# Quantising centred FFN rows instead of normalised ones, with 1/std folded into the product's scale

## The chip, the cores and the metric

One core of a Trainium2 chip runs the whole kernel. The time is the device time of one execution in microseconds, the median of several runs. The kernel before takes 215.09 us (three runs, 214.84 to 215.40).

## The reference

Eight sequences of 512 tokens with 128 features go through a block of FFN, attention and FFN. Each part takes the layer-normalised x and adds to x. The FFN is one int8 matrix product:

```python
def _layernorm(x, axis=-1, eps=1e-05):
    m = jnp.mean(x, axis=axis, keepdims=True)
    v = jnp.var(x, axis=axis, keepdims=True)
    return (x - m) / jnp.sqrt(v + eps)

def _absmax_scale(x, axes):
    amax = jnp.max(jnp.abs(x), axis=axes, keepdims=True)
    return jnp.maximum(amax, 1e-12) / INT8_MAX

def _L0_ffn_ref(lhs, rhs):
    lhs_scale = _absmax_scale(lhs, (2,))
    rhs_scale = _absmax_scale(rhs, (0,))
    q_lhs = jnp.clip(jnp.round(lhs / lhs_scale), -INT8_MAX, INT8_MAX).astype(jnp.int8)
    q_rhs = jnp.clip(jnp.round(rhs / rhs_scale), -INT8_MAX, INT8_MAX).astype(jnp.int8)
    acc = jax.lax.dot_general(q_lhs, q_rhs, (((2,), (0,)), ((), ())), preferred_element_type=jnp.int32)
    return acc.astype(jnp.float32) * lhs_scale * rhs_scale

x = x + 0.5 * _L0_ffn_ref(_layernorm(x), L0_ffn_rhs)
x = x + attention(_layernorm(x))      # 2 heads of 64, rotary angles on half of each head, softmax, output product
x = x + 0.5 * _L0_ffn_ref(_layernorm(x), L0_ffn_rhs)
```

## The kernel before

A sequence lies in SBUF as 4 tiles of 128 tokens by 128 features. Its work is cut into stages, and step s runs each stage for another sequence: A (first FFN) for sequence s + 3, L (layer norm ahead of attention) for s + 2, B (projections, rotary, operands) for s + 1, C (scores and values) for s, D (output product) for s - 1, E (second FFN) for s - 2. Steps -3 to 0 are written out as the start; steps 1 to 8 come from `step(s)` of each engine, of which 2, 3 and 4 are a hardware loop; the end (`last_ffn`) follows. So A runs up to step 4 and E from step 2 on, and both run in steps 2, 3 and 4. Every engine works in the order in which its `step` lists the work, and waits on semaphores.

The FFN part, by engine:

- VectorE: `statistics` (L679, bn_stats, bn_aggr, and var + eps into f_var), `shift` (L696, f_shift or a_shift = -mean / std, 4 elements per partition), `row_scales` (L752: f_amax = row maximum of |f_xn|; f_scale = max(f_amax, 1e-12) / 127; f_inv = 1 / f_scale; f_half = f_scale / 2), `quantise` (L766: f_xs = f_xn * f_inv for A's tiles, then for E's, and f_q = f_xs rounded to bf16 integers), `dequantise` (L799: f_y = product * f_half * rhs_scale). One call of `row_scales` serves A and E together: 4 or 8 elements per partition.
- GpSimd: `layernorm_rstd` (L368, rstd = f_var to the power of -0.5), the rotary products (L319 to L323), `low_part` (L325, q_lo and k_hl: what the fp32r rounding left), and the sums into X: `add_c_out` (L383), `add_e`, `add_a`.
- ACT: `normal_rows` (L473: f_xn or a_xn = x * rstd + shift), the exponentials, and the copies from PSUM.
- TensorE: `ffn_transpose` (L1063, f_q), `ffn_product_a` and `ffn_product_e`, beside all matmuls of attention.

VectorE's order in a step: row maxima of head 0 (with `normalise` of the sequence before), stats_a, add_bias twice, row maxima of head 1 with shift_a between, quantise, normalise, the sum of x2 (L848), stats_l, stats_e, shift_l, dequantise_a, shift_e, dequantise_e. GpSimd's: add_c_out, rstd_a, rotary, low_part twice, rstd_l, rstd_e, add_e, add_a. ACT's: xnT, oT with E's rows, the exponentials of head 0, A's rows, q_high and so on, f_qt, the operands, L's rows, V. In the start, rows of sequence 0 are made by VectorE itself (`rows`, L702), as are those of the last sequence in `last_ffn` (L778).

Of the kernel before, what the change touches and what calls it, by code (L numbers as in the profile page):

```python
# [22 lines left out]
def macaron_block(nc, x_d, wq_d, bq_d, wk_d, bk_d, wv_d, bv_d, wo_d, bo_d, freq_d, rhs_d, out_d):  # L23
# [29 lines left out]
    with ctx:  # L53
# [41 lines left out]
        half_pow = sb("half_pow", [P, 2 * NT])  # L95

# [23 lines left out]
        a_rstd = sb("a_rstd", [P, NT])  # L120
        a_shift = sb("a_shift", [P, NT])
# [229 lines left out]
        def _(pool):  # L351
# [39 lines left out]
            def step(s):  # L391
# [219 lines left out]
        def _(dve):  # L611
# [28 lines left out]
            def ffn_weight_back():  # L640
# [8 lines left out]
                const(v.tensor_copy(rhs_scale[:, :], M2[:, 0:E]))  # L649
# [606 lines left out]
```

## Time and profile before

| | |
|---|---|
| median of the runs | 215.09 us |
| span of the profiled execution | 213.1 us |
| TensorE busy | 188.3 us (88%) |
| VectorE busy | 175.8 us (82%), 546 instructions |
| ACT busy | 132.8 us (62%) |
| GpSimd busy | 113.6 us (53%), 145 instructions |
| chain that ended last | PE 56%; DVE 25%; issue 8%; ACT 3%; DMA 3% |
| granted TensorE clock | 0.996 of full speed |

The span runs from the first instruction to the last of the one execution that was profiled; the run time has about 2 us more around it. PE is TensorE, PEld its weight loads, DVE VectorE, POOL GpSimd. "Chain" follows the work that ended last back from the end, at each point to what released it.

### The profile page before, as it was taken

The page shows a single profiled execution, that of the slowest core. Times are in us where ns is not written, and L with a number is a line of the kernel's source. Part 1 is how long each engine was busy: PE and PEld are TensorE (multiplying, and loading weights), DVE is VectorE, ACT ScalarE, POOL GpSimd, SP SyncE. Part 2 cuts the span into 40 slices and gives each one's busy share as a digit, 9 for nine tenths or more (in the row PEclk, how much of TensorE's full clock was granted, in tenths as well). Part 3 has the DMA queues.
Part 4 walks back from the last instruction along what each step waited for, and adds up shares of the span by engine and source line. Part 5 has one row for each costly group of instructions (what it writes and reads, how often), then busy time and mean ns, then how long its engine had stood idle before and what let it go on. Part 6 is the DMA issues. An engine that isn't in the chain of part 4 may idle for free.

```text
span 213.1 us, 4626 instructions
## 1 busy us (share of the span) xinstructions
PE 188.3 (88%) x1476; PEld 169.1 (79%) x1476; DVE 175.8 (82%) x546; ACT 132.8 (62%) x256; POOL 113.6 (53%) x145
## 2 busy tenths in 40 slices
PE   0285987998999999999999999999999999999751
PEld 0184975988988989897989788979898999898650
DVE  4988889997889898999899989987778866467894
ACT  2034677776577868776978687866777673564301
POOL 5177644691496639338943794386566643001241
PEclk9999999999999999999999999999999999999998
DMA  3523311001100200021002100210021003000111
GB/s 105 88 98 104 96 34 22 0 5 28 25 3 0 49 3 0 0 54 49 0 0 49 49 0 0 48 50 5 0 49 52 0 2 98 3 0 3 49 49 49
DMA packets 5184, 7.02 MB, mean 33 GB/s; under 512 B 944, under 2 KB 2224, under 8 KB 5168
## 3 DMA queue, kind: packets, MB, share of 16 engines
q1 hardware_dynamic: 5168, 6.82, 12.1%
q8 instruction: 9, 0.15, 0.3%
q14 instruction: 7, 0.06, 0.1%
HBM read 2.62 MB, written 2.10 MB: 22 GB/s over the span
## 4 chain that ended last, share of the span: by engine, by line
PE 56%; DVE 25%; issue 8%; ACT 3%; DMA 3%; SPq 2%; POOL 2%; DVEq 1%; ACTq 0%; POOLq 0%
PE ST L985 10%; PE M L992 8%; PE OB L985 7%; PE SM L940 6%; PE ST L972 5%; PE ST L973 5%; DVE f_amax L758 3%; DMA X<-in_L_attn_x 3%; DVE f_xs L771 2%; DVE f_y L805 2%; PE M L1056 2%; DVE f_scale L760 2%; PE SM L1014 2%; DVE f_stats L686 2%; PE M L1110 2%
## 5 line engine op out<-in xcount | busy, mean ns | idle before, releaser
L663 DVE TENSOR_REDUCE q_lo<-SM 128x1 fp32r<-128x512 f32 x64 | 42.7, 686 | 10.0 <-PE SM L940 9.6
L456 ACT ACTIVATE PT<-ST 128x512 f32<-128x512 f32 x64 | 34.7, 594 | 12.7 <-PE ST L973 12.6
L372 POOL TENSOR_TENSOR f_rstd<-f_var,half_pow 128x4 f32<-128x4 f32 x16 | 16.5, 1033 | 38.3 <-DVE f_var L694 38.3
L985 PE MATMUL ST<-V,PT 128*128 128x66 f32 (+1 forms) x256 | 32.2, 275 | 0.5 <-ACT PT L456 0.5
L985 PEld LDWEIGHTS OB<-V,PT 128*128 128x128 f32 x256 | 31.2, 192 | 1.8 <-issue 0.6
L985 PE MATMUL OB<-V,PT 128*128 128x66 f32 (+1 forms) x256 | 32.4, 274 | 0.0
L985 PEld LDWEIGHTS ST<-V,PT 128*128 128x128 f32 x256 | 30.9, 191 | 1.0 <-ACT PT L456 0.6
L940 PE MATMUL SM<-AK,AQ 128*128 128x512 f32 x64 | 28.9, 459 | 1.0 <-DVE q_lo L663 0.9
L992 PE MATMUL M<-w_qkv,xnT 128*128 128x128 f32 x192 | 27.9, 282 | 0.7 <-ACT xnT L497 0.7
L972 PE MATMUL ST<-AQ,AK 128*128 128x512 f32 x64 | 27.6, 432 | 0.0
L992 PEld LDWEIGHTS M<-w_qkv,xnT 128*128 128x128 f32 x192 | 24.4, 191 | 1.5 <-ACT xnT L497 1.1
L973 PE MATMUL ST<-BQ,BK 65*128 65x512 f32 x64 | 25.3, 396 | 0.0
L479 ACT ACTIVATE f_xn<-X,f_shift,f_rstd 128x128 f32<-128x128 f32 (+1 forms) x56 | 23.4, 484 | 2.9 <-DVE f_shift L700 2.9
L372 POOL TENSOR_TENSOR a_rstd<-a_var,half_pow 128x4 f32<-128x4 f32 x8 | 8.1, 1017 | 27.5 <-DVE a_var L694 27.5
L805 DVE SCALAR_TENSOR_TENSOR f_y<-M,f_half,rhs_scale 128x128 f32<-128x128 f32 x60 | 17.0, 344 | 0.0
L466 ACT ACTIVATE AQ<-SM 128x512 fp32r<-128x512 f32 x16 | 9.6, 597 | 9.6 <-PE SM L1004 9.6
L686 DVE BATCH_NORM_STATS2 f_stats<-X 128x6 f32<-128x128 f32 (+1 forms) x64 | 13.9, 280 | 2.0 <-DMA X<-in_L_attn_x 1.4
L940 PEld LDWEIGHTS SM<-AK,AQ 128*128 128x128 f32 x64 | 12.0, 190 | 3.5 <-DVE q_lo L663 2.5
L462 ACT ACTIVATE BQ<-M 65x512 fp32r<-65x512 f32 x16 | 9.5, 592 | 7.5 <-PE M L953 7.1
L972 PEld LDWEIGHTS ST<-AQ,AK 128*128 128x128 f32 x64 | 12.1, 190 | 1.6
L973 PEld LDWEIGHTS ST<-BQ,BK 65*128 65x128 f32 x64 | 12.2, 190 | 1.5
L347 POOL TENSOR_TENSOR X<-f_y,X 128x512 f32<-128x512 f32 (+1 forms) x7 | 8.9, 1274 | 8.3 <-DVE f_y L805 8.3
(134 smaller groups left out, 397.1 us busy)
## 6 DMA issues: line engine op xcount, KB each, us to landing
X<-in_L_attn_x SPq DMA_DIRECT2D x8, 256.0 KB, 2.6
BK<-AK SPq DMA_DIRECT2D x16, 128.0 KB, 2.2
out<-X SPq DMA_DIRECT2D x7, 256.0 KB, 2.0
out<-X SPq DMA_DIRECT2D x2, 128.0 KB, 1.8
rhs_sb<-in_L_ffn_rhs SPq DMA_DIRECT2D x1, 64.0 KB, 2.4
w_qkv<-in_L_attn_Wq SPq DMA_DIRECT2D x1, 64.0 KB, 2.1
w_qkv<-in_L_attn_Wk SPq DMA_DIRECT2D x1, 64.0 KB, 2.1
w_qkv<-in_L_attn_Wv SPq DMA_DIRECT2D x1, 64.0 KB, 1.9
```

Source lines behind the costliest of these rows:

```text
L372: g.tensor_tensor(rstd[:, n0:n1], var[:, n0:n1], half_pow[:, n0:n1], ALU.pow).then_inc(rstd_ok, 1)
L456: a.activation(PT[h][:, kt, :], ST[kt % 2][:, :], ACT.Exp, scale=SCALE).then_inc(exp_ok[h], 1)
L466: a.activation(AQ[h][:, :], SM[0][:, :], ACT.Copy).then_inc(aq_ok[h], 1)
L479: last = a.activation(xn[:, o + t:o + t + 1, :], tile_of(b, t), ACT.Identity, bias=sh[:, o + t:o + t + 1], scale=rstd[:, o + t:o + t + 1])
L663: v.tensor_reduce(q_lo[:, h, qt, HD:HD + 1], SM[qt % 2][:, :], AX.X, ALU.max, negate=True).then_inc(max_ok[h], 1)
L686: last = v.bn_stats(st[:, o + t, :], tile_of(b, t))
L805: last = v.scalar_tensor_tensor(f_y[:, o + t, :], bank[:, t * E:(t + 1) * E], f_half[:, o + t:o + t + 1], rhs_scale[:, :], ALU.mult, ALU.mult)
L940: t_.matmul(SM[qt % 2][:, :], AQ[h][:, qt * P:(qt + 1) * P], AK[h][:, :], start=True, stop=True).then_inc(sm_ps[h], 1)
L972: t_.matmul(ST[kt % 2][:, :], AK[h][:, kt * P:(kt + 1) * P], AQ[h][:, :], start=True, stop=False)
L973: t_.matmul(ST[kt % 2][:, :], BK[h][:, kt * P:(kt + 1) * P], BQ[h][:, :], start=False, stop=True).then_inc(st_ps[h], 1)
L985: last = t_.matmul(OB[h][:, qt * VW:(qt + 1) * VW], PT[h][:, kt, qt * P:(qt + 1) * P], V[:, bass.ds(b * NT + kt, 1), h, :].rearrange("p t ...
L992: last = t_.matmul(bank[:, t * E:(t + 1) * E], xnT[:, t * P:(t + 1) * P], w_qkv[:, i, :], start=True, stop=True)
```

## The change

The FFN rows are no longer normalised before they are quantised. f_xn becomes mean - x, which needs no std, and since the row's scale divides out, the quantised integers are those of (x - mean) against its own row maximum. The std comes back only in the way from product to f_y: f_back = f_amax * rstd, a new product on GpSimd (`way_back`), takes the place of f_half, and the constant 0.5 / 127 goes into rhs_scale. f_scale and f_half are removed: f_inv is the reciprocal of f_amax itself, the factor -127 goes into f_xs (now a scalar_tensor_tensor), and the floor of the maximum is a 129th column of f_xn that holds a constant. All three shifts leave VectorE; a_shift is made by GpSimd from a_negm = -mean and a_rstd, the f_shifts are not needed. GpSimd so gets f_back per round and a_negm and a_shift per L. In GpSimd's order way_back stands behind the two low_parts; in the start, rstd_a(-1) moves behind low_part, and way_back(-1) stands ahead of add_c_out(-1). The rows in `last_ffn` and of the first sequence wait for the mean and not for rstd.

```diff
+AMAX_FLOOR = 1e-12 * math.sqrt(1e-5)
...
-        f_xn = sb("f_xn", [P, 2 * NT, E])
+        f_xn = sb("f_xn", [P, 2 * NT, E + 1])
...
+            g.memset(f_xn[:, :, E:E + 1], AMAX_FLOOR).then_inc(floor_ok, 1)
+            g.memset(neg_one[:, :], -1.0).then_inc(floor_ok, 1)
...
             def rstd_a(s):
-                layernorm_rstd(f_rstd, f_var, 0, NT, fa_var_ok, fa_rstd_ok, f_xn_a, cnt("A", s))
+                after(pool, (True, f_back_ok, rounds(s) - 1))
+                layernorm_rstd(f_rstd, f_var, 0, NT, fa_var_ok, fa_rstd_ok, cnt("A", s))
 
             def rstd_l(s):
-                layernorm_rstd(a_rstd, a_var, 0, NT, a_var_ok, a_rstd_ok, a_xn_ok, cnt("L", s))
+
+                first = isinstance(s, int) and s == -2
+                if not first:
+                    pool.wait_ge(floor_ok, 2)
+                    pool.wait_ge(a_var_ok, cnt("L", s))
+                    g.tensor_tensor(a_negm[:, :], a_mv[:, :, 0], neg_one[:, 0:NT], ALU.mult).then_inc(a_negm_ok, 1)
+                after(pool, (True, a_xn_ok, cnt("L", s) - 1))
+                layernorm_rstd(a_rstd, a_var, 0, NT, a_var_ok, a_rstd_ok, cnt("L", s))
+                if not first:
+                    pool.wait_ge(a_negm_ok, cnt("L", s) - 1)
+                    pool.wait_ge(a_rstd_ok, cnt("L", s))
+                    g.tensor_tensor(a_shift[:, :], a_negm[:, :], a_rstd[:, :], ALU.mult).then_inc(a_shift_ok, 1)
...
+            def way_back(s):
+
+                lo, hi = slots(s)
+                if runs("A", s):
+                    pool.wait_ge(fa_rstd_ok, cnt("A", s))
+                if runs("E", s):
+                    pool.wait_ge(fe_rstd_ok, cnt("E", s))
+                pool.wait_ge(f_amax_ok, rounds(s))
+                after(pool, (True, f_y_a, prev("A", s)))
+                after(pool, (runs("E", s - 1), f_y_e, prev("E", s)))
+                g.tensor_tensor(f_back[:, lo:hi], f_amax[:, lo:hi], f_rstd[:, lo:hi], ALU.mult).then_inc(f_back_ok, 1)
...
                     low_part(pool, g, s, 0)
                     low_part(pool, g, s, 1)
+                way_back(s)
                 if runs("L", s):
                     rstd_l(s)
...
             rotate(pool, g, -1, 0)
+            way_back(-2)
+            low_part(pool, g, -1, 0)
             rstd_a(-1)
-            low_part(pool, g, -1, 0)
             rstd_l(-1)
+            way_back(-1)
             add_c_out(-1)
...
-                    last = a.activation(xn[:, o + t:o + t + 1, :], tile_of(b, t), ACT.Identity, bias=sh[:, o + t:o + t + 1],
-                                        scale=rstd[:, o + t:o + t + 1])
+                    last = a.activation(f_xn[:, o + t:o + t + 1, 0:E], tile_of(b, t), ACT.Identity, bias=f_mv[:, o + t, 0:1], scale=-1.0)
...
-                const(v.tensor_copy(rhs_scale[:, :], M2[:, 0:E]))
+                const(v.tensor_scalar(rhs_scale[:, :], M2[:, 0:E], 0.5, 1.0 / INT8_MAX, ALU.mult, ALU.mult))
...
-                v.tensor_scalar(f_scale[:, lo:hi], f_amax[:, lo:hi], 1e-12, 1.0 / INT8_MAX, ALU.max, ALU.mult).then_inc(f_scale_ok, 1)
-                dve.wait_ge(f_scale_ok, rounds(s))
-                v.reciprocal(f_inv[:, lo:hi], f_scale[:, lo:hi]).then_inc(f_inv_ok, 1)
-                v.tensor_scalar(f_half[:, lo:hi], f_scale[:, lo:hi], 0.5, None, ALU.mult).then_inc(f_half_ok, 1)
+                v.reciprocal(f_inv[:, lo:hi], f_amax[:, lo:hi]).then_inc(f_inv_ok, 1)
                 dve.wait_ge(f_inv_ok, rounds(s))
...
-                    last = v.tensor_tensor(f_xs[:, o:o + NT, :], f_xn[:, o:o + NT, :],
-                                           f_inv[:, o:o + NT].unsqueeze(2).broadcast_to([P, NT, E]), ALU.mult)
+                    last = v.scalar_tensor_tensor(f_xs[:, o:o + NT, :], f_xn[:, o:o + NT, 0:E], -INT8_MAX,
+                                                  f_inv[:, o:o + NT].unsqueeze(2).broadcast_to([P, NT, E]), ALU.mult, ALU.mult)
...
-                rows(f_xn, s - 2, f_mv, f_rstd, NT, fe_rstd_ok, f_xn_e, cnt("E", s))
+                centred_rows(s - 2, NT, (fe_mv_ok, cnt("E", s)), f_xn_e)
...
                 dve.wait_ge(*mm)
-
+                dve.wait_ge(f_back_ok, rounds(s))
...
-                if runs("A", s):
-                    shift_a(s)
...
-                if runs("L", s):
-                    shift_l(s)
...
-                if runs("D", s) and not (isinstance(s, int) and s == LAST - 1):
-                    shift_e(s)
```

## Rows read from the trace of the kernel before

**Rows 1.** Stages of steps 3, 5: length; busy PE, PEld, DVE, ACT, POOL; clock, DMA

```profile
97.20:118.80 21.60, 21.12 (x168) 18.84 (x168) 19.94 (x61) 16.54 (x33) 13.84 (x17) 1.00 0.09 24
...
140.20:160.30 20.10, 20.07 (x161) 18.45 (x162) 15.54 (x46) 14.09 (x29) 13.86 (x17) 1.00 0.10 27
```

**Rows 2.** Timelines, DVE and POOL, step 3: start, us, instruction, idle before

```profile
103.50 1.37 DVE L663 TENSOR_REDUCE q_lo<-SM 128x1 fp32r<-128x512 f32 x2 [0.36 <-PE SM L940]
105.44 1.22 DVE L758 TENSOR_REDUCE f_amax<-f_xn 128x8 f32<-128x1024 f32 x1 [0.57 <-ACT f_xn L479]
106.69 1.04 DVE L760 TENSOR_SCALAR f_scale<-f_amax 128x8 f32<-128x8 f32 x1
107.77 0.20 DVE L762 RECIPROCAL f_inv<-f_scale 128x8 f32<-128x8 f32 x1
107.89 1.08 DVE L763 TENSOR_SCALAR f_half<-f_scale 128x8 f32<-128x8 f32 x1
108.89 1.28 DVE L771 TENSOR_TENSOR f_xs<-f_xn,f_inv 128x512 f32<-128x512 f32 x2
110.20 0.69 DVE L776 TENSOR_SCALAR f_q<-f_xs 128x1024 bf16<-128x1024 f32 x1
...
114.91 0.16 DVE L700 SCALAR_TENSOR_TENSOR a_shift<-a_mv,a_rstd 128x4 f32<-128x4 f32 x1
...
116.21 0.16 DVE L700 SCALAR_TENSOR_TENSOR f_shift<-f_mv,f_rstd 128x4 f32<-128x4 f32 x1
...
106.43 1.27 POOL L333 TENSOR_TENSOR q_lo<-qk,q_hi 128x512 fp32r<-128x512 f32 x1 [0.17 <-ACT q_hi L503]
107.67 1.27 POOL L337 TENSOR_TENSOR k_hl<-qk,k_hl 128x512 fp32r<-128x512 f32 x1
113.59 1.02 POOL L372 TENSOR_TENSOR a_rstd<-a_var,half_pow 128x4 f32<-128x4 f32 x1 [4.65 <-DVE a_var L694]
```

**Rows 3.** The same timelines in step 1

```profile
64.80 1.71 DVE L771 TENSOR_TENSOR f_xs<-f_xn,f_inv 128x512 f32<-128x512 f32 x1
66.55 1.39 DVE L776 TENSOR_SCALAR f_q<-f_xs 128x512 bf16<-128x512 f32 x1
...
64.66 1.31 POOL L333 TENSOR_TENSOR q_lo<-qk,q_hi 128x512 fp32r<-128x512 f32 x1 [0.22 <-ACT q_hi L503]
65.92 1.72 POOL L337 TENSOR_TENSOR k_hl<-qk,k_hl 128x512 fp32r<-128x512 f32 x1
```

**Rows 4.** Timelines of DVE and PE in step 0

```profile
48.23 0.43 DVE L776 TENSOR_SCALAR f_q<-f_xs 128x512 bf16<-128x512 f32 x1
...
48.71 0.40 PE L1069 MATMUL M<-ident_b,f_q 128*128 128x128 bf16 x4 [0.97 <-DVE f_q L776]
```

**Rows 5.** Timeline of DVE in the start

```profile
11.55 0.87 DVE L686 BATCH_NORM_STATS2 f_stats<-X 128x6 f32<-128x128 f32 x4 [0.52 <-DMA X<-in_L_attn_x]
...
32.05 0.86 DVE L700 SCALAR_TENSOR_TENSOR a_shift<-a_mv,a_rstd 128x4 f32<-128x4 f32 x1
...
36.95 0.43 DVE L776 TENSOR_SCALAR f_q<-f_xs 128x512 bf16<-128x512 f32 x1
```

**Rows 6.** Timelines of DVE and POOL in step 8 and the end

```profile
200.40 0.80 DVE L843 TENSOR_TENSOR X<-M,X 128x256 f32<-128x256 f32 x2
...
203.87 2.03 DVE L707 TENSOR_SCALAR f_xn<-X,f_mv,f_rstd 128x128 f32<-128x128 f32 x4 [0.17 <-POOL f_rstd L372]
...
206.66 0.17 DVE L760 TENSOR_SCALAR f_scale<-f_amax 128x4 f32<-128x4 f32 x1
...
203.78 1.27 POOL L347 TENSOR_TENSOR X<-f_y,X 128x512 f32<-128x512 f32 x1
```

**Rows 7.** Groups by line and shape: busy us, mean ns, idle before

```profile
L805 DVE SCALAR_TENSOR_TENSOR f_y<-M,f_half,rhs_scale 128x128 f32<-128x128 f32 x60 | 17.0, 344 | 0.0
...
L425 POOL TENSOR_TENSOR trig<-sines 128x64 f32<-128x64 f32 x1 | 0.3, 321 | 0.0
...
L657 DVE TENSOR_TENSOR c_out<-M,bo_row 128x128 f32<-128x128 f32 x1 | 0.3, 292 | 0.0
```

More of the change, by code:

```diff
@@ L104, in macaron_block @@
         f_rstd = sb("f_rstd", [P, 2 * NT])
-        f_xn = sb("f_xn", [P, 2 * NT, E])
-        f_shift = sb("f_shift", [P, 2 * NT])
+        f_xn = sb("f_xn", [P, 2 * NT, E + 1])
         f_amax = sb("f_amax", [P, 2 * NT])
-        f_scale = sb("f_scale", [P, 2 * NT])
-        f_half = sb("f_half", [P, 2 * NT])
+        f_back = sb("f_back", [P, 2 * NT])
         f_inv = sb("f_inv", [P, 2 * NT])
@@ L412, in _ @@
             rstd_a(-3)
+            way_back(-3)
             pool.wait_ge(ld_w3, 16 * 8)
@@ L484, in rows_a, with rows_e @@
             def rows_a(s):
-                normal_rows(s + 3, f_xn, f_shift, f_rstd, 0, (fa_shift_ok, cnt("A", s) - 1), f_xn_a, (f_xs_ok, rounds(s) - 1))
+                centred_rows(s + 3, 0, (fa_mv_ok, cnt("A", s)), f_xn_a, (f_xs_ok, rounds(s) - 1), range(NT))
+            def rows_e(s, tiles):
+                centred_rows(s - 2, NT, (fe_mv_ok, cnt("E", s)), f_xn_e, (f_xs_ok, rounds(s) - 1), tiles)
             def rows_l(s):
-                normal_rows(s + 2, a_xn, a_shift, a_rstd, 0, (a_shift_ok, cnt("L", s) - 1), a_xn_ok, (a_xnTp, prev("L", s)))
-            def rows_e(s, tiles):
-                normal_rows(s - 2, f_xn, f_shift, f_rstd, NT, (fe_shift_ok, cnt("E", s)), f_xn_e, (f_xs_ok, rounds(s) - 1), tiles)
+                act.wait_ge(a_shift_ok, cnt("L", s) - 1)
+                after(act, (True, a_xnTp, prev("L", s)))
+                for t in range(NT):
+                    last = a.activation(a_xn[:, t:t + 1, :], tile_of(s + 2, t), ACT.Identity, bias=a_shift[:, t:t + 1],
+                                        scale=a_rstd[:, t:t + 1])
+                last.then_inc(a_xn_ok, 1)
             def copy_xnT(s):
@@ L778, in last_ffn @@
             def last_ffn(s):
[L780 to L781 removed]
+                xn, xs, q, y = (buf[:, NT:2 * NT, 0:E] for buf in (f_xn, f_xs, f_q, f_y))
+                centred_rows(s - 2, NT, (fe_mv_ok, cnt("E", s)), f_xn_e)
                 row_scales(s)
                 for j in range(2):
[L784 to L785 removed]
+                    v.scalar_tensor_tensor(half(xs, j), half(xn, j), -INT8_MAX, half(f_inv[:, NT:2 * NT], j).unsqueeze(2).broadcast_to([P, NT // 2, E]),
+                                           ALU.mult, ALU.mult).then_inc(half_xs[j], 1)
                     dve.wait_ge(half_xs[j], 1)
@@ L792, in last_ffn @@
                         i = NT + j * NT // 2 + t
-                        last = v.scalar_tensor_tensor(f_y[:, i, :], HALF_Y[j][:, t * E:(t + 1) * E], f_half[:, i:i + 1],
+                        last = v.scalar_tensor_tensor(f_y[:, i, :], HALF_Y[j][:, t * E:(t + 1) * E], f_back[:, i:i + 1],
                                                       rhs_scale[:, :], ALU.mult, ALU.mult)
@@ L868, in _ @@
             ffn_weight()
-            rows(f_xn, -3 + 3, f_mv, f_rstd, 0, fa_rstd_ok, f_xn_a, cnt("A", -3))
+            centred_rows(0, 0, (fa_mv_ok, cnt("A", -3)), f_xn_a)
             quantise(-3)
@@ L875, in _ @@
             stats_l(-2)
-            shift_a(-2)
             rotary_angles()
             output_constant()
-            rows(a_xn, -2 + 2, a_mv, a_rstd, 0, a_rstd_ok, a_xn_ok, cnt("L", -2))
+            first_rows_l(-2)
             quantise(-2)
```

60 lines of the change are left out of this document (29 added, 31 removed).

## The prediction

> **What bounds the kernel now.** I read the chain of waits first. It gives TensorE 56% and VectorE 25% of the span (the table of the profile has the line), so neither engine is the whole answer, and the next question is where each one rules. The table by stage answers it: the step from 97.2 us takes 21.6 us with VectorE busy for 19.94 of them, the one from 140.2 us takes 20.1 us with TensorE busy for 20.07 [rows 1]. The first row stands for three of its kind, steps 2, 3 and 4, which carry both FFNs (slots 0 to 7 of the quantiser) and last 21.4 to 21.6 us; the second for four, steps 1, 5, 6 and 7, which carry one and last 20.0 to 20.1. A step with two FFNs has eight more small matmuls, an estimate of 0.45 us, so TensorE alone would need 20.5 us. Some 1.1 us of each of the three steps is VectorE's, and no more than 3.3 us can be won there. In steps 1, 5, 6 and 7 a saving on VectorE is worth nothing.
>
> Third, the timelines of VectorE and GpSimd side by side in step 3 [rows 2]. f_scale has 8 elements per partition and takes 1.05 us; it ends at 107.73, when GpSimd's q_lo, begun at 106.43, ends (107.70). f_half takes 1.08 us and ends at 108.97, with GpSimd's k_hl (108.94). Unblocked, f_scale (of 4 elements) takes 0.17 us [rows 6]. So the two instructions are not dear: they wait for GpSimd. The question is whether what comes next waits just as well.
>
> **The removed scale operations.** Step 1 answers that [rows 3]. There f_xs, a product of two SBUF operands of which a pair takes 1.28 us in step 3 (0.69 for one, the next begun 0.1 before its end) [rows 2], took 1.71: it ended at 66.51, 0.54 us after q_lo's end (65.97). GpSimd's k_hl then took 1.72 us in place of 1.27 and ended at 67.64, and f_q, 0.43 us unblocked [rows 4], took 1.39 and ended 0.30 us after it. The two engines alternate, one instruction each. I put step 3 through this pattern. f_amax ends at 106.66. Without f_scale, f_inv (0.20) runs to 106.89 and f_xs asks at 106.92, with q_lo running to 107.70; the first f_xs ends at 107.70 + 0.54 = 108.24, k_hl at 107.70 + 1.67 = 109.37, the second f_xs at 109.37 + 0.54 = 109.91, and f_q (0.69, perhaps 0.1 behind GpSimd's new f_back) at 110.7. If both f_xs go ahead of k_hl, it ends near 110.1 and f_q 0.56 later, again 110.7. Before, f_q ended at 110.89 [rows 2]. Of 2.1 us of "scale operations" the step gets back **0.2**.
>
> What the row shows is a stall that moves from the 2-port f_scale to a two-input f_xs. The Trainium skill (SBUF — State Buffer, "Who interferes with whom") says just this: a VectorE instruction with two SBUF inputs contends with a GpSimd instruction that reads SBUF, as one in a 2-port mode does. By that rule the saving per step is the 0.2 us above; if f_xs were free of it, 110.89 - (106.92 + 1.28 + 0.69) = 2.0 us would be free on VectorE. The rule speaks against the change, and by 1.71 against 0.69 us the trace agrees.
>
> **The removed shifts.** Behind f_q, a_shift and the second f_shift go, 0.16 us each, of which some 0.04 overlap a neighbour; the second also stands up against the power on GpSimd [rows 2]. I take 0.15 for each. The f_shift earlier in the step stands ahead of a reduction at 103.50 that waits 0.36 us for TensorE [rows 2]: nothing. Together 0.2 + 0.15 + 0.15 = 0.5 us per step, all on the round trip f_amax, f_q, f_y, row maxima, transposes, scores, exponentials, f_xn, f_amax. Three steps give **1.5 us**; 21.1 us is still above TensorE's 20.5.
>
> **What GpSimd gets.** Three small products per step: f_back, a_negm, a_shift. The nearest rows are 0.32 us for 64 elements [rows 7] and 1.27 for 512 [rows 2], so 2.1 ns per element and 0.19 us for 4; bounds 0 and 0.32. f_back stands behind k_hl, where GpSimd is idle for 4.65 us until a_var comes [rows 2]; queued behind it are a_rstd, f_rstd and the residual sums, all of which wait for later VectorE work. Nothing, as long as that gap is there; without it each costs its 0.2 us. With a_negm ahead of the power and a_shift behind it, a_shift is ready at 113.59 + 0.15 + 1.02 + 0.25 = 115.0, where VectorE's was ready at 115.07 [rows 2]: nothing, and with 0.32 each 0.2 us later for ACT, whose a_xn nobody awaits in these steps. The waits added on VectorE (for f_back, f_xn and rstd) are for things long done. ACT's centred rows may start earlier, but they stand in its order behind the exponentials: nothing. The 129th column costs 8 elements, 8 ns.
>
> **f_xs in its new form.** A scalar_tensor_tensor of two SBUF operands with 512 elements isn't in the trace. f_y, that form on 128 elements from PSUM, takes 344 ns, the plain sum c_out of the same size 292 [rows 7]. The 52 ns are per instruction or per element (0.4 ns, so 0.2 us for 512). Bounds 0 and +0.2 us, nothing excludes a few ns below zero. I take 0.05, already within the rounding above, because the form on 4 elements (a_shift) takes 0.16 us, like f_scale's 0.17 [rows 2, 6].
>
> **The start.** Up to 11.5 us VectorE is waiting for the second block's load [rows 5], so the shorter first round gives nothing. At 32.05 a_shift waits for GpSimd's sum, 0.86 us [rows 5]; without it the row maxima end 0.75 us sooner. But GpSimd's add_c_out(-1), which ran there, now stands behind way_back(-1), that is behind f_amax of the next round. From f_amax's end, GpSimd has f_back from 0.08 to 0.27 and asks with the sum at about 0.23; VectorE asks with f_xs at 0.25. If f_xs is first, only f_q waits for one sum and ends at 37.05. If GpSimd is first, f_xs and f_q each wait for one of two sums and f_q ends at 38.05. Before it was 37.38 [rows 5]. Carried through step 0, where f_scale and f_half go as in step 3 (f_q at 48.3 in place of 48.66, and TensorE stood idle for 0.97 us for it [rows 4]), the first gives -0.7 us at that transpose, the second +0.25. The race is undecided on 0.02 us; I take the middle, **0.2 us** gained.
>
> **The end.** Unblocked, f_scale costs f_xs 0.20 us and f_half nothing, for it runs beside f_inv. In step 8 the sum into X at 200.40 follows f_q directly [rows 6], but must then await the product: 0.15 of the 0.20. The last rows no longer wait for the power, yet at 203.87 the first of them waits 1 us for GpSimd's add_e, begun at 203.78 [rows 6]. Now that row asks near 203.65, goes first, and the other three wait for add_e: end at 205.75 in place of 205.90, 0.15. Then f_scale's 0.20. Sum **0.5 us**. Bounds: 0.3 if add_e still wins, 1.4 if all four rows go ahead of it.
>
> **Sum.** 0.2 + 1.5 + 0.5 = 2.2 us of the 213.1 us span. The median of the runs, 215.09, lies 2.0 us above the span, for what lies around it, and that doesn't change: 215.09 - 2.2 = **212.9 us**.
>
> **Rivals.**
> (a) *The stalls go altogether.* f_xs would have to pass q_lo. Then TensorE becomes the bound: 3.3 us in steps 2 to 4, 0.97 in step 0 and 0.5 at the end, 4.8 in all: 210.3 us. Against it stands f_xs with 1.71 us [rows 3]. Chance 0.08.
> (b) *f_xs is dearer by 0.2 us.* Two in each of three steps are 1.2 us, one each in the start, step 0 and the end 0.6 more: 212.9 + 1.8 = 214.7 us. For it speak the 344 against 292 ns [rows 7]. Chance 0.14.
> (c) *The shifts were covered.* If TensorE or ACT holds the round trip of steps 2 to 4 once VectorE gives, only the start and the end remain: 214.4 us. VectorE's 19.94 of 21.6 us speaks against it [rows 1]. Chance 0.11.
> (d) *Slower: the new f_xs runs at half the rate of the plain product.* 512 elements more cycles are about 0.5 us each; eight to nine lie on the path (six in steps 2 to 4, one each in start, step 0 and end): 4.8 us against 2.2, 217.7 us. The kernel is slower from a price of 0.25 us on. f_y speaks against it: at half rate it would take some 292 + 133 = 425 ns, not 344 [rows 7]. Chance 0.08.
> (e) *It doesn't do what it says*: the eight-element operations vanish but f_back on GpSimd lands between VectorE's two f_xs and f_q and takes the 0.2 back; the steps give 0.3 each: 213.5 us, within the forecast's case.
>
> The forecast, with either end of the race, 0.57; 0.02 is left for slower in ways not seen. From 211.3 (the end's 1.4 and the race won) to 214.8 (above b) lie 0.57 + 0.14 + 0.11 = 0.82. A measurement can tell about 0.3%, 0.65 us, from no change. Faster by more than that: forecast, (a), half of (c) and a little of (b), 0.75. Same: the rest of (b) and (c), 0.15. Slower 0.10.
>
> **What would show it.** In the changed kernel's timeline of steps 2 to 4: f_xs of about 1.3 us and another one blocked by q_lo and k_hl, f_q ending some 4.0 us after f_amax's end (now 4.2), stage lengths of 21.1 us. f_xs of 0.7 each with f_q 2.2 us after it would mean (a); an unblocked f_xs of 0.9 (b), of 1.2 (d). In the start: which of f_xs and the sum with c_out comes first. At the end: one row ahead of add_e. The prediction is wrong if stage lengths stay at 21.6.

## The result and the profile after

| | before | after |
|---|---|---|
| median of the runs | 215.25 us (4 runs, 214.84 to 217.35) | **213.41 us** (4 runs, 212.31 to 214.25) |
| span of the profiled execution | 213.1 us | 212.5 us |
| steps 2, 3, 4 | 21.55, 21.60, 21.48 us | 21.11, 21.08, 20.98 us |
| granted TensorE clock in the profiled execution | 0.996 | 0.973 |
| VectorE | 175.8 us, 546 instructions | 170.2 us, 499 instructions |
| GpSimd | 113.6 us, 145 instructions | 122.8 us, 174 instructions |

The ratio of the times is 0.9875, with a 95% interval of 0.9829 to 0.9921: faster, by 1.8 us. (Before has one run more here than in the section above, of 217.35 us.) The steps of this table and of all that follow are the distance between the starts of the same projection matmuls (M<-w_qkv,xnT x8) in two steps, as 98.81 and 119.88 us in step 3 here.

The stages (length; busy PE, PEld, DVE, ACT, POOL; clock, DMA), of which the last three answer to [rows 1], and two lines of the page, the clock in 40 slices and the ACT lines of the groups (busy, mean ns, idle before):

```profile
20.00:26.30 6.30, 5.61 (x30) 5.09 (x29) 4.38 (x16) 2.68 (x4) 3.52 (x7) 0.50 0.37 95
...
98.10:119.20 21.10, 20.78 (x169) 18.87 (x170) 19.66 (x56) 15.80 (x33) 15.24 (x20) 1.00 0.09 25
119.20:140.20 21.00, 20.90 (x170) 19.08 (x171) 19.64 (x56) 15.79 (x33) 15.15 (x20) 1.00 0.09 25
140.20:160.20 20.00, 20.00 (x162) 18.34 (x161) 15.11 (x42) 13.71 (x29) 14.78 (x19) 1.00 0.14 41
```

```profile
PEclk9998599999999999999999999999999999999995
```

```profile
L513 ACT ACTIVATE f_xn<-X,f_mv 128x128 f32<-128x128 f32 x32 | 10.3, 394 | 0.6 <-DVE f_mv L729 0.6
...
L527 ACT ACTIVATE a_xn<-X,a_shift,a_rstd 128x128 f32<-128x128 f32 x16 | 6.6, 486 | 0.0
```

The two-FFN steps are 0.5 us shorter each, 1.46 together; the one-FFN steps are what they were. VectorE lost 5.6 us of busy time, and GpSimd gained 9.2: its new products, and waits for VectorE, which count as busy. From 20.0 to 26.8 us the granted clock was at 0.50 of full, its 1.2 GHz level, which the profile of before shows only behind its last matmuls; a group of eight projection matmuls took 2.08 us there instead of 1.16. That costs this execution 2.0 us: the transposes of a_xn begin at 19.60 us in both profiles, the first matmul of the row maxima (SM<-AK,AQ) at 30.93 before and at 32.94 after. The clock fell once more at 207.7 us, behind which the last matmuls run. So the two spans can't be compared as they are.

The timelines of VectorE and GpSimd in step 3 (start, us, instruction, idle before), which answer to [rows 2]:

```profile
105.79 1.23 DVE L794 TENSOR_REDUCE f_amax<-f_xn 128x8 f32<-128x1032 f32 x1 [0.20 <-ACT f_xn L513]
107.05 0.20 DVE L796 RECIPROCAL f_inv<-f_amax 128x8 f32<-128x8 f32 x1
107.29 3.36 DVE L804 SCALAR_TENSOR_TENSOR f_xs<-f_xn,f_inv 128x512 f32<-128x512 f32 x2
110.69 0.69 DVE L809 TENSOR_SCALAR f_q<-f_xs 128x1024 bf16<-128x1024 f32 x1
...
107.13 1.28 POOL L336 TENSOR_TENSOR q_lo<-qk,q_hi 128x512 fp32r<-128x512 f32 x1 [0.21 <-PE M L976]
108.38 1.73 POOL L340 TENSOR_TENSOR k_hl<-qk,k_hl 128x512 fp32r<-128x512 f32 x1
110.05 0.66 POOL L410 TENSOR_TENSOR f_back<-f_amax,f_rstd 128x8 f32<-128x8 f32 x1
```

The pair of f_xs, 1.28 us unblocked, takes 3.36, and k_hl 1.73 in place of 1.27: f_xs waits for q_lo, k_hl for the first f_xs, the second f_xs for k_hl. f_q ends 4.36 us after f_amax, where it was 4.23 before. So the removed operations did not shorten this stretch at all if it is read from f_amax. It has to be read from q_lo, the instruction that VectorE meets: q_lo's start to f_q's end is 4.46 us in [rows 2] and 4.25 here.

The start, which answers to [rows 5] and [rows 4]:

```profile
33.44 2.58 DVE L701 TENSOR_REDUCE q_lo<-SM 128x1 fp32r<-128x512 f32 x4 [1.82 <-PE SM L963]
35.93 0.68 DVE L794 TENSOR_REDUCE f_amax<-f_xn 128x4 f32<-128x516 f32 x1
36.65 0.18 DVE L796 RECIPROCAL f_inv<-f_amax 128x4 f32<-128x4 f32 x1
36.86 0.69 DVE L804 SCALAR_TENSOR_TENSOR f_xs<-f_xn,f_inv 128x512 f32<-128x512 f32 x1
37.59 1.40 DVE L809 TENSOR_SCALAR f_q<-f_xs 128x512 bf16<-128x512 f32 x1
...
36.75 0.20 POOL L410 TENSOR_TENSOR f_back<-f_amax,f_rstd 128x4 f32<-128x4 f32 x1 [3.48 <-issue]
36.90 3.21 POOL L417 TENSOR_TENSOR X<-X,c_out 128x512 f32<-128x512 f32 x2
```

VectorE won the race for f_xs by 0.04 us (36.86 against 36.90): f_xs runs unblocked, and f_q, between the two sums, takes 1.40 us instead of 0.43.

The end, which answers to [rows 6], with the four rows of f_xn one by one, and below them the same rows in the kernel before:

```profile
200.08 0.80 DVE L875 TENSOR_TENSOR X<-M,X 128x256 f32<-128x256 f32 x2 [0.24 <-PE M L1079]
...
203.33 0.28 DVE L748 TENSOR_SCALAR f_xn<-X,f_mv 128x128 f32<-128x128 f32 x1
203.52 1.32 DVE L748 TENSOR_SCALAR f_xn<-X,f_mv 128x128 f32<-128x128 f32 x1
204.76 0.47 DVE L748 TENSOR_SCALAR f_xn<-X,f_mv 128x128 f32<-128x128 f32 x2
205.27 0.69 DVE L794 TENSOR_REDUCE f_amax<-f_xn 128x4 f32<-128x516 f32 x1
205.99 0.18 DVE L796 RECIPROCAL f_inv<-f_amax 128x4 f32<-128x4 f32 x1
206.21 0.42 DVE L817 SCALAR_TENSOR_TENSOR f_xs<-f_xn,f_inv 128x256 f32<-128x256 f32 x1
...
203.49 1.27 POOL L350 TENSOR_TENSOR X<-f_y,X 128x512 f32<-128x512 f32 x1
```

```profile
203.87 1.26 DVE L707 TENSOR_SCALAR f_xn<-X,f_mv,f_rstd 128x128 f32<-128x128 f32 x1 [0.17 <-POOL f_rstd L372]
205.06 0.85 DVE L707 TENSOR_SCALAR f_xn<-X,f_mv,f_rstd 128x128 f32<-128x128 f32 x3
```

Before, the first row was the one that waited for GpSimd's add_e (here at 203.49, before at 203.78), and three followed it. Now one row has passed, the second waits, and two follow.

### The profile page after: what moved, and what is told of

It reads as the page before. It is cut to its first block, busy times and chain, and to the rows that moved or that the text cites. A ratio compares the mean times of both kernels' runs of the same rounds, so it can differ in the third digit from the quotient of the medians.

```text
span 212.5 us, 4644 instructions
## 1 busy us (share of the span) xinstructions
PE 190.2 (90%) x1476; PEld 171.9 (81%) x1476; DVE 170.2 (80%) x499; ACT 127.7 (60%) x256; POOL 122.8 (58%) x174
## 4 chain that ended last, share of the span: by engine, by line
PE 62%; DVE 21%; issue 7%; DMA 2%; SPq 2%; ACT 2%; DVEq 1%; POOL 0%; ACTq 0%
PE ST L1008 10%; PE M L1015 10%; PE OB L1008 9%; PE SM L963 6%; PE ST L995 5%; PE ST L996 5%; DVE f_y L839 3%; PE M L1079 3%; DVE f_xs L804 3%; DMA X<-in_L_attn_x 2%; DVE q_lo L701 2%; DVE f_amax L794 2%; PE M L1133 2%; PE SM L1037 2%; DVE f_stats L724 2%
## 5 line engine op out<-in xcount | busy, mean ns | idle before, releaser
L1015 PE MATMUL M<-w_qkv,xnT 128*128 128x128 f32 x192 | 30.2, 298 | 0.7 <-ACT xnT L535 0.7
L1015 PEld LDWEIGHTS M<-w_qkv,xnT 128*128 128x128 f32 x192 | 26.6, 207 | 1.6 <-ACT xnT L535 1.3
L513 ACT ACTIVATE f_xn<-X,f_mv 128x128 f32<-128x128 f32 (+1 forms) x56 | 18.3, 394 | 0.6 <-DVE f_mv L729 0.6
L839 DVE SCALAR_TENSOR_TENSOR f_y<-M,f_back,rhs_scale 128x128 f32<-128x128 f32 x60 | 16.6, 342 | 1.6 <-PE M L1107 1.0
L804 DVE SCALAR_TENSOR_TENSOR f_xs<-f_xn,f_inv 128x512 f32<-128x512 f32 x15 | 17.3, 1167 | 0.4
L410 POOL TENSOR_TENSOR f_back<-f_amax,f_rstd 128x4 f32<-128x4 f32 (+1 forms) x13 | 4.3, 331 | 18.9 <-DVE f_amax L794 15.4
L322 POOL TENSOR_TENSOR rope_c<-qk,cos 128x256 f32<-128x256 f32 x15 | 10.9, 730 | 5.6 <-DVE qk L783 5.5
```

The lines of the kernel that those rows point to most:

```text
L513: last = a.activation(f_xn[:, o + t:o + t + 1, 0:E], tile_of(b, t), ACT.Identity, bias=f_mv[:, o + t, 0:1], scale=-1.0)
L804: last = v.scalar_tensor_tensor(f_xs[:, o:o + NT, :], f_xn[:, o:o + NT, 0:E], -INT8_MAX, f_inv[:, o:o + NT].unsqueeze(2).broadcast_to([P, ...
L839: last = v.scalar_tensor_tensor(f_y[:, o + t, :], bank[:, t * E:(t + 1) * E], f_back[:, o + t:o + t + 1], rhs_scale[:, :], ALU.mult, ALU.mult)
L1015: last = t_.matmul(bank[:, t * E:(t + 1) * E], xnT[:, t * P:(t + 1) * P], w_qkv[:, i, :], start=True, stop=True)
```

## The experiments

My theory was that f_q is timed by GpSimd's queue (q_lo, k_hl), that the rest of a step's gain is the two shifts, and that the start and the end add what the prediction says. The rivals were ACT's shorter rows as the source of the gain, and rival (a): TensorE as the bound once the stalls are gone. Later two questions came up: what the fall of the clock hides, and a gap in the start. The first four kernels ran on one chip (before: 217.08 us there, 12 runs), the second four on another (before: 216.86, 17 runs), the last three on a third (217.4, 3 runs). Before itself is 1.6 to 2.2 us slower there than in the first measurement, at granted clocks of 0.974 to 0.993. Each ratio is to before on the same chip; no profile of before was kept there, so steps are compared with the first one.

**The changed kernel again.** No edit.

> The changed kernel once more, so that the others of this set stand beside it on one chip. Both theories: 2 us faster than before (1.5 to 2.8), steps 2 to 4 of about 21.1, 21.1 and 20.8 us. Its start has a stretch at half the TensorE clock in the profiled execution (20 to 27 us); whether that comes again is open.

Measured: 213.11 us (6 runs, 212.21 to 214.39), ratio 0.9832 (0.979 to 0.9875); steps 21.09, 21.08, 21.02. The steps repeat to 0.04 us. The medians lie 3.97 us apart, more than the 1.5 to 2.8 expected; before ran at clocks of 0.975 to 0.987 there and this kernel at 0.980 to 0.992, so part of it is the clock's. The clock fell here too, from about 21.5 to 25 us, behind a rest of TensorE of 3.06 us.

**ACT's rows at their old length.** ACT also waits once, at its start, for the tile that holds -1 (not shown).

```
-   last = a.activation(f_xn[...], tile_of(b, t), ACT.Identity, bias=f_mv[:, o + t, 0:1], scale=-1.0)
+   last = a.activation(f_xn[...], tile_of(b, t), ACT.Identity, bias=f_mv[:, o + t, 0:1], scale=neg_one[:, 0:1])
```

> The changed kernel, but ACT's centred rows take their factor -1 from a tile in SBUF, not as an immediate. In the changed kernel a row takes 394 ns, before it took 484. Theory 1 (ACT's shorter rows are a term of the gain, since f_amax waits for them): rows of 484 ns again, f_amax starts 0.37 us later in each of steps 2 to 4, and the kernel loses 3 x 0.37 = 1.1 us against the changed one. Theory 2 (f_q is timed by GpSimd's q_lo, which waits for TensorE, so that VectorE's head start ends in the wait of f_xs): the same rows, but steps 2 to 4 within 0.1 us of the changed kernel's, and within 0.3 us in all. A row that stays at 394 ns would mean that the missing second pointer wasn't the reason.

Measured: 213.51 us (6 runs, 212.99 to 214.69), ratio 0.9866 (0.9826 to 0.9905); steps 21.11, 21.11, 21.02. ACT's group by shape, and the two timelines in step 3:

```profile
L514 ACT ACTIVATE f_xn<-X,f_mv,neg_one 128x128 f32<-128x128 f32 x32 | 13.3, 486 | 0.6 <-DVE f_mv L730 0.6
```

```profile
105.29 1.23 DVE L795 TENSOR_REDUCE f_amax<-f_xn 128x8 f32<-128x1032 f32 x1 [0.57 <-ACT f_xn L514]
...
106.79 3.00 DVE L805 SCALAR_TENSOR_TENSOR f_xs<-f_xn,f_inv 128x512 f32<-128x512 f32 x2
109.82 0.69 DVE L810 TENSOR_SCALAR f_q<-f_xs 128x1024 bf16<-128x1024 f32 x1
...
106.28 1.28 POOL L336 TENSOR_TENSOR q_lo<-qk,q_hi 128x512 fp32r<-128x512 f32 x1 [0.23 <-ACT q_hi L542]
```

The rows take 486 ns again, f_amax waits 0.57 us for them instead of 0.20, and f_xs waits as much less (3.00 against 3.36). f_q ends 4.23 us after q_lo's start, as in the changed kernel (4.25), and the steps are as long. ACT's 0.37 us are worth nothing in the steps: whoever reaches GpSimd's queue earlier waits longer in it. The medians lie 0.40 us apart, a little more than the 0.3 expected, but the runs of the two overlap, and two of the six had a clock of 0.973 and 0.974.

**Only the scale operations removed from before.** The shifts, and the normalised rows, stay; the floor of 1e-12 is left out. The same is done in `last_ffn`, and f_y and rhs_scale take over the factors as in the change (not shown).

```
-   v.tensor_scalar(f_scale[...], f_amax[...], 1e-12, 1.0 / INT8_MAX, ALU.max, ALU.mult)
-   v.reciprocal(f_inv[...], f_scale[...])
-   v.tensor_scalar(f_half[...], f_scale[...], 0.5, None, ALU.mult)
+   v.reciprocal(f_inv[...], f_amax[...])
...
-   last = v.tensor_tensor(f_xs[...], f_xn[...], f_inv[...], ALU.mult)
+   last = v.scalar_tensor_tensor(f_xs[...], f_xn[...], INT8_MAX, f_inv[...], ALU.mult, ALU.mult)
```

> The kernel before with one part of the change: f_scale and f_half are gone, f_inv is the reciprocal of f_amax, 127 goes into f_xs as scalar_tensor_tensor and 0.5/127 into rhs_scale; rows, shifts and GpSimd's work stay as before. (The floor of 1e-12 on the row maximum is left out.) Theory 1 (the stall moves from f_scale and f_half to f_xs): in steps 2 to 4 the pair of f_xs takes 3.0 us or more in place of 1.28, f_q ends at most 0.3 us sooner after f_amax, these steps stay at 21.3 to 21.6 us, and the kernel gains 0.3 to 1.2 us, most of it in step 0 and at the end. Rival (the removed operations are what the change gained by): steps 2 to 4 at 21.1 us or less, the whole gain of about 2 us or more.

Measured: 214.45 us (7 runs, 213.97 to 215.27), ratio 0.9907 (0.9874 to 0.994); steps 21.41, 21.33, 21.25, that is 0.14, 0.27 and 0.23 shorter than before's. Step 3:

```profile
105.57 1.22 DVE L756 TENSOR_REDUCE f_amax<-f_xn 128x8 f32<-128x1024 f32 x1 [0.57 <-ACT f_xn L477]
...
107.06 3.01 DVE L766 SCALAR_TENSOR_TENSOR f_xs<-f_xn,f_inv 128x512 f32<-128x512 f32 x2
110.11 0.69 DVE L771 TENSOR_SCALAR f_q<-f_xs 128x1024 bf16<-128x1024 f32 x1
...
106.56 1.28 POOL L331 TENSOR_TENSOR q_lo<-qk,q_hi 128x512 fp32r<-128x512 f32 x1
107.80 1.73 POOL L335 TENSOR_TENSOR k_hl<-qk,k_hl 128x512 fp32r<-128x512 f32 x1
```

Here, with ACT's rows unchanged, f_q ends 4.01 us after f_amax and 4.24 after q_lo's start: the 4.0 of the prediction, and its 0.2 us per step. What is left of the changed kernel's gain, 0.30, 0.25 and 0.27 us, fits the two shifts, for which the prediction has 0.30; this is by difference, since no run takes out the shifts alone, but ACT's rows, the other candidate, are worth nothing (above). The total doesn't fit as well: 2.63 us below before where I expected 0.3 to 1.2, and that alone would speak for the rival. The steps, which ran at full clock in both profiles, decide against it with 0.64 us in all, and against the changed kernel on the same chip this one is 1.34 us slower. How much of the 2.63 us is the clock's (0.979 to 0.987 here, 0.975 to 0.987 in before) is not shown.

**GpSimd's two products behind f_q.** The changed kernel with low_part held until f_q is done, k_hl first and then q_lo, so that in the steps nothing on GpSimd meets the quantiser.

```
+   pool.wait_ge(f_q_ok, rounds(s))
+   low_part(pool, g, s, 1)
    low_part(pool, g, s, 0)
-   low_part(pool, g, s, 1)
```

> The changed kernel, but GpSimd makes k_hl and q_lo only when f_q of the step is done, so that f_xs and f_q find it silent. Theory 1 (GpSimd's reads are what f_xs waits for): the pair of f_xs takes 1.28 us, f_q ends 2.3 us after f_amax in place of 4.36, steps 2 to 4 fall to TensorE's 20.5 us, and the kernel is 1.5 to 2.8 us faster than the changed one (up to 0.9 of it in step 0). Rival (f_xs is slow by its form or by the 129 element stride of its input): f_xs stays above 1.5 us each and the kernel is no faster than the changed one. If k_hl, now later by 0.5 us, is late for TensorE's transposes, part of the gain is lost there, in step 0 above all.

Measured: 211.83 us (6 runs, 209.86 to 212.22), ratio 0.9759 (0.9714 to 0.9804); steps 20.63, 20.65, 20.55. Stages, and step 3:

```profile
97.30:118.00 20.70, 20.65 (x171) 18.87 (x170) 17.90 (x57) 15.67 (x33) 14.40 (x20) 1.00 0.09 25
```

```profile
104.14 1.23 DVE L795 TENSOR_REDUCE f_amax<-f_xn 128x8 f32<-128x1032 f32 x1 [0.20 <-ACT f_xn L514]
...
105.64 1.29 DVE L805 SCALAR_TENSOR_TENSOR f_xs<-f_xn,f_inv 128x512 f32<-128x512 f32 x2
106.97 0.69 DVE L810 TENSOR_SCALAR f_q<-f_xs 128x1024 bf16<-128x1024 f32 x1
...
107.74 1.28 POOL L340 TENSOR_TENSOR k_hl<-qk,k_hl 128x512 fp32r<-128x512 f32 x1 [2.47 <-DVE f_q L810]
```

The pair of f_xs is back at 1.29 us and f_q ends 2.29 us after f_amax, but a step gives 0.45 us, not 2.0: TensorE is busy for 20.65 of its 20.70 us, and the chain that ended last runs through this step on TensorE alone but for 0.05 us. This is rival (a)'s end of the line, reached by another way, and its estimate of TensorE's 20.5 us per step was right to 0.15. Against the changed kernel the medians differ by 1.28 us, where I expected 1.5 to 2.8; this kernel's runs had the lower clock (0.976 to 0.985 in five of six, against 0.980 to 0.992).

**The clock taken out of the comparison.** Four more dummy matmuls ahead of the start's transposes and three ahead of the last FFN, in the kernel before, in the changed one, and in that with low_part behind f_q.

```
-   keep_clock(14)
+   keep_clock(18)
...
-   keep_clock(13, SM[0])
+   keep_clock(16, SM[0])
```

> The kernel before with four more idle matmuls (ident by ident, no result used) at 12 us in the start and three more at the end, so that TensorE rests for less than the 1.8 us it now has ahead of the transposes of a_xn, and the 2 us ahead of the last ones. Theory 1 (the slow stretch of TensorE at 21 to 27 us comes from that rest, in both kernels, and has nothing to do with the change): the granted clock of the whole execution is 0.99 or more in nearly every run in place of 0.975 to 0.987, and the kernel gains 1 to 2 us against the one before on the same chip. Rival (the slow stretch has another cause): the clock and the time stay.

> The changed kernel with the same seven idle matmuls. Theory 1: clock 0.99 or more, and 2.2 to 3.0 us less than the kernel before with the same matmuls, which is the change without the clock's share. Rival (the change gains by a better clock in the start): less than 1.5 us between these two.

> The changed kernel with k_hl and q_lo behind f_q (as in the earlier run that gained 1.3 us on the changed kernel) and the seven idle matmuls. If both act by themselves, 1.3 to 2.0 us less than the changed kernel with the matmuls alone: steps 2 to 4 stay at 20.6 us. If the clock's gain was part of the first, less than 1 us.

Measured: before so 215.62 us (12 runs, 215.34 to 216.69; clocks 0.983 to 0.997), ratio 0.9948 (0.9925 to 0.9972); the changed kernel so 212.58 (6 runs, 212.47 to 212.74; clocks 0.991 to 0.999), ratio 0.9808 (0.9773 to 0.9844); with low_part behind, 210.79 (6 runs, 210.38 to 211.34), ratio 0.9721 (0.9685 to 0.9756). The dummies made the fall rarer, not impossible: before's clock is at 0.99 or more in nine of the twelve runs, and the kernel gained 1.24 us by them; in the profile of the third the fall is there (1.62 and 2.02 us for groups that take 1.16 and 1.11 at full clock). What matters here is the pair at nearly full clock: **215.62 - 212.58 = 3.04 us** is what the change is worth, just above the 3.0 expected here at most, where the predicted sum was 2.2; the fastest run of the one and the slowest of the other lie 2.6 us apart. Steps 2 to 4 are 21.53, 21.54, 21.44 against 21.08, 21.10, 20.98: 1.35 us. From the first eight matmuls of step 7 (M<-ident, at 182.29 and 179.44 us) to the start of VectorE's last sum into X it is 29.08 against 28.54 us, so the end gives 0.54.

For the start I count from the first f_stats of the second block, which begins when its load has landed, 12.82 and 12.53 us: to the end of head 0's row maxima 23.22 against 22.05 us, to TensorE's transposes of f_q in step 0 37.14 against 36.01. So the start gives 1.13 us, of which the row maxima have 1.17 and the quantiser of step -1 takes 0.39 back; step 0 gives 0.35. The three parts make 3.02 us. (The spans of the two profiles differ by 3.4 us, of which 0.29 is the block that landed sooner.) a_shift's wait can explain 0.78 of the 1.17. The other 0.39 were there already at the first row maxima (19.86 against 19.47), and going back in both timelines it comes from one place (the kernel before with the dummies, VectorE):

```profile
16.24 0.87 DVE L686 BATCH_NORM_STATS2 a_stats<-X 128x6 f32<-128x128 f32 x4
17.64 0.38 DVE L691 BATCH_NORM_AGGREGATE a_mv<-a_stats 128x2 f32<-128x6 f32 x4 [0.54 <-DVE a_stats L686]
```

In the profile of after, and in d2_clock, the second follows the end of the first after 0.11 us. The same 0.54 stands in the first profile of before; in the changed kernel it is missing, and in c3_scale_ops_only, which has two instructions fewer ahead of it, a gap of 0.24 us stands two instructions later, behind the second a_mv.

**All three edits, and the start's order.** The best kernel: add_c_out(-1) back ahead of way_back(-1), and the second sum held until f_q(-1) is done.

```
    rstd_l(-1)
-   way_back(-1)
    add_c_out(-1)
+   way_back(-1)
+   pool.wait_ge(f_q_ok, rounds(-1))
    step(0)
```

> As the last one, and in the start GpSimd's two sums with c_out are moved out of the way of f_xs and f_q: the first stands ahead of way_back(-1) as in the kernel before, the second waits for f_q. Theory (each 1.28 us sum that stands in the way of f_q costs VectorE 0.97 us there): f_q of that round ends 0.9 us sooner, and the kernel gains 0.3 to 0.9 us on the one without this. Rival (TensorE or GpSimd holds the start there): no more than 0.2 us.

Measured: **209.95 us** (6 runs, 209.70 to 210.92), ratio 0.9694 (0.9656 to 0.9732), 0.84 us below the third. In its start f_q takes 0.43 us again:

```profile
35.26 0.69 DVE L806 SCALAR_TENSOR_TENSOR f_xs<-f_xn,f_inv 128x512 f32<-128x512 f32 x1
35.98 0.43 DVE L811 TENSOR_SCALAR f_q<-f_xs 128x512 bf16<-128x512 f32 x1
...
32.53 1.28 POOL L417 TENSOR_TENSOR X<-X,c_out 128x512 f32<-128x512 f32 x1
```

The first sum now runs beside the row maxima, which read PSUM, and holds up nobody.

**The gap of the start moved.** Two or four memsets of VectorE, into a tile that nobody reads, ahead of the second block's statistics, in its wait for the load, in the kernels of d1 and d2.

```
    ffn_weight_back()
+   v.memset(spare[:, 0:4], 1.0)
+   v.memset(spare[:, 4:8], 1.0)
    stats_a(-2)
```

> The kernel of d1_before_clock with two small memsets of VectorE (128 x 4, into a tile that nobody reads) ahead of the statistics of the second block, where VectorE stood idle for 1.61 us. In before and in d1_before_clock VectorE stops for 0.54 us between the last a_stats and the first a_mv of the start (16.37 us in before); in the changed kernel this stop is not there, and in c3_scale_ops_only, which has two instructions fewer ahead of that place, a stop of 0.24 us stands two instructions later. Theory S (the stop belongs to a place in VectorE's instruction stream): it moves two instructions earlier, between the second and the third a_stats or just ahead, and is 0.3 to 0.6 us long. Theory W (it belongs to what a_mv waits for): it stays ahead of the first a_mv with 0.54 us. The time changes by less than 0.3 us by either.

> The kernel of d2_clock with the same two memsets at the same place (idle for 1.93 us there). Theory S: the changed kernel lost the stop because it has fewer VectorE instructions ahead of it; two more bring a stop of 0.2 to 0.6 us back within four instructions of the first a_mv, and the time is 0.2 to 0.5 us above d2_clock's 212.6. Theory W: no stop there, 212.6.

> The same with four memsets. Theory S: the stop is there, two instructions earlier than with two memsets, 212.8 to 213.1. Theory W: no stop, 212.6.

Measured: 215.48 us (2 runs), 213.07 (2 runs, 212.46 and 213.69) and 213.57 (2 runs, 212.99 and 214.16), ratios 0.9914, 0.9803 and 0.9826; with two runs each these can't be told apart, and in the profiles of the first and the third the clock fell for some 3 us of the start, as in the changed kernel (0.990 and 0.985 over the span). The timelines can. Before with two memsets, then the changed kernel with two, then with four:

```profile
15.79 0.87 DVE L687 BATCH_NORM_STATS2 a_stats<-X 128x6 f32<-128x128 f32 x4
16.77 0.38 DVE L692 BATCH_NORM_AGGREGATE a_mv<-a_stats 128x2 f32<-128x6 f32 x4
```

```profile
15.52 0.98 DVE L725 BATCH_NORM_STATS2 a_stats<-X 128x6 f32<-128x128 f32 x4
```

```profile
15.12 0.69 DVE L346 TENSOR_TENSOR X<-f_y,X 128x512 f32<-128x512 f32 x1
16.34 0.87 DVE L725 BATCH_NORM_STATS2 a_stats<-X 128x6 f32<-128x128 f32 x4 [0.53 <-DVE X L346]
```

In before, two instructions of 0.06 us make the gap vanish; in the changed kernel two bring 0.11 us inside the four a_stats (0.98 for 0.87), four bring 0.53 us ahead of them. Nothing that a_mv waits for was touched, so the gap goes with the VectorE instructions that stand ahead of it and not with the wait: theory W is out. In the two profiles without memsets (d1 and the first one) it stands at the same instruction though the load landed 1.27 us apart, so it doesn't go by the time either. The changed kernel with memsets shows a second such place, in step 2, between the f_stats. Without memsets, then with two:

```profile
91.43 0.87 DVE L724 BATCH_NORM_STATS2 f_stats<-X 128x6 f32 x4
```

```profile
91.10 1.05 DVE L725 BATCH_NORM_STATS2 f_stats<-X 128x6 f32 x4
```

With four the group takes 1.11 us, and the stop stands one f_stats earlier. Step 2 lasts 21.27 and 21.33 us there instead of 21.09; steps 3 and 4, which run the same code of the loop again, are as long as before. That is what theory S says, a stop at a place in the instruction stream. My numbers for S were half right: I expected 0.3 to 0.6 us in before with two memsets and found none, and 0.2 to 0.6 in the second kernel and found 0.11. From the load to f_q's end in that round the five kernels take 10.20 (d1), 9.76 (with two), 9.61 (d2), 9.72 and 10.04 us. By this the changed kernel would owe about 0.4 of its 3.04 us to where its code happens to lie. That is an estimate from the timelines: no total shows it, and in the profile of before with two memsets, where the clock fell, nothing of the 0.44 is left at TensorE's transposes of f_q in step 0 (37.28 us from the first f_stats, 37.14 in d1). What the place is (a block of instructions being fetched) is a guess. The Trainium skill (Runtime: NRT & Kernel Launch, "Instruction fetch mechanics") says that instructions come in blocks of 256 and that crossing into the next is mostly hidden; no run here shows where the blocks begin.

## Why the prediction was right, and where it was not

Predicted 212.9 us in a range of 211.3 to 214.8; measured 213.41. The total hides two errors of opposite sign: the change is worth 3.04 us at even clock, not 2.2, and the clock took some of it back in the first measurement. That the total came out so near is luck; that steps 2 to 4 did is not. (The lower bound has a slip of its own: the end's 0.9 and the race's 0.5 off 212.9 make 211.5, not 211.3.)

- **Steps 2 to 4, 1.5 us.** Measured 1.46 in the first pair of profiles and 1.35 in d1 and d2. The split held too: 0.2 for the scale operations (0.14 to 0.27, alone), 0.3 for the shifts (0.25 to 0.30). By the prediction's working f_q would end 4.27 us after q_lo's start (110.7 against 106.43); it was 4.25. The prediction said that it would be wrong if the stages stayed at 21.6; they went to 21.1.
- **The stall moves to f_xs.** Right, and the reason why 2.1 us of VectorE instructions in [rows 2] were worth 0.2. The sign that I named for it, f_q 4.0 us after f_amax, was right only in c3; in the changed kernel it was 4.36, because ACT's rows came 0.37 us earlier and the lead ended in the queue. I had written that those rows change nothing, which was so, but had not seen that they would get shorter, nor that f_amax is the wrong end to measure from. The rule that spoke against the change (the Trainium skill, SBUF — State Buffer, "Who interferes with whom") held: with low_part out of the way the two f_xs take 0.69 and 0.68 us (c4), and with it the pair takes 3.36 where two would take 1.28.
- **f_xs in its new form, 0.05 with bounds 0 and 0.2.** 0.69 us unblocked, as the plain product in [rows 2]: nothing. Rivals (b) and (d) are out. The 52 ns between f_y and c_out in [rows 7], both of which read PSUM, come neither with the form nor with the element. What is left is that f_y's scalar is a pointer where f_xs has an immediate: at the end a row of f_xn takes 0.33 us with two pointers and 0.28 with one. No run separates it for this form.
- **GpSimd's small products, 0.19 us each.** 0.20 for f_back and for a_negm. In steps 2 to 4 f_back takes 0.66, for it waits for the second f_xs; f_q follows f_xs after 0.04 us and takes its 0.69 all the same: rival (e) is out.
- **The start, 0.2 us.** Mis-sized, at two places. The race: I took the middle of -0.7 and +0.25 because 0.02 us decided. VectorE won it in every profile of the changed order (36.86 against 36.90 us in the first), and what then came was the predicted end: 1.13 us less the 0.39 of the gap is 0.74. The middle of two outcomes is a time that neither gives, and the sum should have had the likelier one. The gap: 0.39 us that I had read past, as a wait of VectorE for itself, and that no reading of the diff would give.
- **The end, 0.5 us.** 0.54 in d1 and d2, but of its three terms only f_scale's 0.20 came as said (from the rows' end to f_xs 0.97 against 1.18 us in the first pair). The 0.15 ahead of the sum into X was nothing: in d1 and d2 it is 19.21 and 19.22 us from step 7's first matmuls to that sum, which now waits 0.24 us for TensorE's product. The 0.15 for the rows was mis-sized: from the sum to the end of the rows it is 5.50 against 5.16 us in the first pair and 5.50 against 5.14 in d1 and d2, 0.34 and 0.36. One row passed add_e, just as predicted; what I had not seen is that a row without its second pointer is shorter (0.28 us for 0.33, and 0.20 for 0.26 from one start to the next). The two errors cancel. In the first measurement the second fall of the clock took another 0.25 us behind f_xs (from f_xs to f_y 2.22 us against 1.97).
- **Rival (a)**, which I had at 210.3 us. It isn't what the change does, but c4 with the dummies, at 210.79 us on its own chip, shows that the place exists.
- **The clock**, which the prediction does not name. In [rows 1] and in the whole profile of before it is 1.00 in these stages, and one profile without a fall says little on what the runs do: on the other chips before itself took 216.86 and 217.08 us, at 0.974 to 0.993.

What remains open: which event lets the clock fall in one run and not in the next. The length of TensorE's rest ahead of it does not decide alone. In the profiles the clock fell behind rests of 1.61 (c2), 1.76 (c4), 1.91 (e1), 2.03 (after), 2.04 (d3), 2.50 (e3), 3.06 (c1) and 3.15 us (c3), and did not behind 1.35 (d4), 1.48 (d1), 1.72 (d2), 1.75 (e2) and 1.78 (before). Nor does the granted clock tell all: it reads 1.00 from the start on, but in before the dummy matmuls begin every 0.21 us until 16.9 us and every 0.11 behind that, and this switch lies between 14.8 and 17.9 us in the thirteen profiles. The clock falls in both kernels, so it doesn't take the change. Open as well is what sets the second block's load, after which f_stats began between 11.55 and 12.82 us.

## What to carry to other kernels

When an instruction waits for a neighbour's queue, removing it frees only the distance between its place in that queue and the next instruction's: put the remaining instructions through the same queue on paper, and measure from the queue's own landmark (here q_lo), not from the instruction ahead. If the stall itself is the cost, take the neighbour's work out of the way: moving low_part behind f_q gave 1.3 to 1.8 us for two lines, after which TensorE was the bound. And compare kernels with the clock held up in both: a loss of 2 us in a 7 us stretch at half clock is as large as the whole change.

## What the runs showed of the hardware

- An activation of 128 x 128 fp32 with the scale as an immediate takes 394 ns, with a pointer of one element per partition 486 (c2). The Trainium skill (ScalarE: Activation LUTs, "What ACT_TABLE_LOAD costs") gives about 93 ns for each pointer operand, and the trace agrees by its 92: it could have been read ahead of time.
- VectorE and GpSimd take turns instruction by instruction on products of two SBUF operands: a pair of f_xs of 1.28 us takes 3.0 to 3.4 with two products of 1.27 opposite, which take 1.28 and 1.73. With nothing opposite the pair takes 1.29 (c4).
- VectorE stopped for up to 0.54 us at a place that moves with the instructions ahead of it: two memsets of 0.06 us removed one such stop (e1), four brought one of 0.53 us (e3), and the same four a second one in step 2, which that step then lasted longer by 0.24 us. What the place is stays open.
- TensorE at its 1.2 GHz level for 6.8 us in the start (granted 0.50, eight projections 2.08 us against 1.16) puts all that follows 2.0 us later.
